# Attention of a routed ViT layer on one core: diagonal mask and mean over heads formed in PSUM, dots moved out by ScalarE, engine loops unrolled

## The edit

- TensorE starts each PSUM bank of the dots with one matmul of constants (`mask_l` times `mask_r`, fp32r) that writes the diagonal's large negative value, 252 and 216 columns wide. The 48 dots matmuls then add to that, where each of them started its own region before.
- 12 further matmuls for a pair, over all 128 partitions of q and k (two heads at once), add up the sum over heads in 36 extra columns of the first bank.
- ScalarE moves dots and sum out with two activations (`dots_out`), a pair ahead, into one of two buffers. VectorE's `negated_dots`, its reduce over heads and the small operation that made the mean are gone.
- The loops of the engines over pairs are written out; the last load of expert weights also waits for the dots buffer that now lies in its region.

```diff
             def dots(s):
                 if s == 0:
-                    pe.wait_ge(s_cleared, 1)
+                    pe.wait_ge(mask_set, 2)
                 wait(pe, d_ev, s)
+                for odd in range(2):
+                    k = slice(64 * odd, 64 * odd + N)
+                    w = (HP + 1 - odd) * N
+                    nc.tensor.matmul(ps[:, 4 + odd, 0:w], mask_l[k, :], mask_r[k, 0:w], start=True, stop=False,
+                                     skip_group_check=True)
                 for m in range(HP):
                     for b in range(2):
                         c0 = s * PT + b * N
                         for odd in range(2):
                             o = 64 * odd
-                            mm = nc.tensor.matmul(ps[64 * b:64 * b + N, 4 + odd, m * N:(m + 1) * N],
-                                                  qT[o:o + 64, m, c0:c0 + N], kT[o:o + 64, m, c0:c0 + N],
-                                                  start=True, stop=True)
+                            nc.tensor.matmul(ps[64 * b:64 * b + N, 4 + odd, m * N:(m + 1) * N],
+                                             qT[o:o + 64, m, c0:c0 + N], kT[o:o + 64, m, c0:c0 + N],
+                                             start=False, stop=False, skip_group_check=True)
+                for m in range(HP):
+                    for b in range(2):
+                        c0 = s * PT + b * N
+                        mm = nc.tensor.matmul(ps[64 * b:64 * b + N, 4, HP * N:HP * N + N],
+                                              qT[:, m, c0:c0 + N], kT[:, m, c0:c0 + N],
+                                              start=False, stop=(m == HP - 1), skip_group_check=True)
                 mm.then_inc(s_mm, 1)
...
-            def negated_dots(s):
...
-                nc.vector.tensor_tensor(
-                    out=dd.rearrange("p (o m) n -> p o m n", o=2)[:, :, :, ::-1],
-                    in0=ps[:, 4:6, 0:HP * N].rearrange("p o (m n) -> p o m n", m=HP),
-                    in1=const("diag").unsqueeze(1).unsqueeze(1).broadcast_to([P, 2, HP, N]), op=ALU.add)\
-                    .then_inc(d_ev, 1)
...
-                nc.vector.tensor_reduce(sraw[:, 0, :], dd.rearrange("p h n -> p n h"), axis=AX.X,
-                                        op=ALU.add).then_inc(se_sum, 1)
...
-                nc.vector.scalar_tensor_tensor(out=se[:, 0, :], in0=sraw[:, 0, :], scalar=-1.0 / HEADS,
-                                               in1=const("diag_out"), op0=ALU.mult, op1=ALU.add)\
-                    .then_inc(se_done, 1)
...
+            for s in range(2, PAIRS):
+                row_sums(s - 2, s % 2)
+                inverses(s - 2)
+                largest(s, s % 2)
+                row_max(s - 1, 1 - s % 2)
+                drop(s, s % 2)
...
+            def dots_out(s):
+
+                act.wait_ge(s_mm, s + 1)
+                wait(act, dropped, s - 1)
+                wait(act, logit, s - 1)
+                nc.scalar.activation(dd[s % 2].rearrange("p (o m) n -> p o m n", o=2)[:, :, :, ::-1],
+                                     ps[:, 4:6, 0:HP * N].rearrange("p o (m n) -> p o m n", m=HP), ACT.Copy)
+                nc.scalar.activation(se[s % 2][:, 0, ::-1], ps[:, 4, HP * N:HP * N + N], ACT.Copy,
+                                     scale=-1.0 / HEADS).then_inc(d_ev, 1)
...
             def pair(s, par):
 
+                dots_out(s)
                 pT_out(s - 3)
                 exps(s - 2, par)
                 o_out(s - 3)
```

More of the change, by code:

```diff
@@ L66 @@
 _at = 0
-for _n, _w in (("ident", P), ("upper", P), ("diag", N), ("diag_out", N), ("tri", 64), ("iota", EXP),
+for _n, _w in (("ident", P), ("upper", P), ("mask_l", P), ("mask_r", HP * N + N), ("tri", 64), ("iota", EXP),
                ("steps", 8 * STEPS), ("group", 2 * TILES), ("spare", TT), ("token", TT), ("count", XL)):
@@ L84, in constants @@
         if p % 64 < N:
-            col("diag")[p, p % 64] = -BIG
-            col("diag_out")[p, N - 1 - p % 64] = -3 * BIG
+            col("mask_l")[[p % 64, p % 64 + 64], p] = 1
+            for m in range(HP):
+                col("mask_r")[p, m * N + p % 64] = -BIG
+            col("mask_r")[p, HP * N + p % 64] = 2 * HEADS * BIG
     col("tri")[:] = np.tril(np.ones((8, 8))).reshape(-1)
@@ L131, in build @@
         with nc.sbuf_tensor("wq_high", [P, 6 * INNER], fp22) as wq_high_all:
-            pass
+            with nc.sbuf_tensor("dots1", [P, HEADS, N], fp32) as dots1:
+                with nc.sbuf_tensor("mask_left", [P, P], fp22) as mask_l:
+                    with nc.sbuf_tensor("mask_right", [P, HP * N + N], fp22) as mask_r:
+                        pass
         region_experts = sb("region_experts", [P, A_W])
@@ L218, in build @@
         vv = [take2(INNER, "p (h d) -> p h d", h=HEADS) for _ in range(2)]
-        dd = take2(HEADS * N, "p (h n) -> p h n", h=HEADS)
+        dd = [take2(HEADS * N, "p (h n) -> p h n", h=HEADS), dots1]
         rr = [take2(HEADS * N, "p (h n) -> p h n", h=HEADS) for _ in range(2)]
@@ L222, in build @@
         pT = take2(HEADS * PT, "p (h b n) -> p h b n", h=HEADS, b=2)
-        sraw = take2(N, "p (h n) -> p h n", h=1)
         mx = take2(HEADS * 8, "p (h n) -> p h n", h=HEADS)
-        se = take2(N, "p (h n) -> p h n", h=1)
+        se = [take2(N, "p (h n) -> p h n", h=1) for _ in range(2)]
         rowm = take2(HEADS, "p (h n) -> p h n", h=HEADS)
@@ L304, in build @@
             "common_high_weights", "common_low_weights", "xn_high", "xn_low", "common_up_in", "common_down_in"))
-        h_done, h_out_b, s_cleared = sem("h_done"), sem("h_with_b_out"), sem("dots_banks_cleared")
+        h_done, h_out_b, mask_set = sem("h_done"), sem("h_with_b_out"), sem("mask_set")
         ln_chain, ve_done, rl_done, hn_done, hT_mm, hT_ev = (sem(n) for n in (
@@ L311, in build @@
             "qk_ev", "v_ev", "dots_ev", "pT_ev", "oT_ev"))
-        top8, dropped, se_sum, se_done, logit, rmax, shifted, expd, summed, invd, probs = (sem(n) for n in (
-            "top8", "dropped", "se_sum", "se_done", "logits_ready", "row_max", "shifted", "exp_done",
+        top8, dropped, logit, rmax, shifted, expd, summed, invd, probs = (sem(n) for n in (
+            "top8", "dropped", "logits_ready", "row_max", "shifted", "exp_done",
             "row_sum", "row_inv", "probs_ready"))
@@ L380, in _ @@
             sp.wait_ge(v_mm, PAIRS)
+            sp.wait_ge(s_mm, PAIRS)
+            sp.wait_ge(dropped, PAIRS)
             sp.dma_start(w1a[0:DH, 0:COMMON], w1[0:DH, 1:EXP]).then_inc(w1_in, 16)
@@ L861, in _, with largest @@
                                     op=ALU.add).then_inc(h_out_b, 1)
-            dve.wait_ge(hT_low, 4)
-            nc.vector.memset(ps[:, 4:6, 0:HP * N], 0.0).then_inc(s_cleared, 1)
-            def negated_dots(s):
-                dve.wait_ge(s_mm, s + 1)
+            def largest(s, par):
+                dve.wait_ge(d_ev, s + 1)
                 wait(dve, dropped, s)
-                nc.vector.tensor_tensor(
-                    out=dd.rearrange("p (o m) n -> p o m n", o=2)[:, :, :, ::-1],
-                    in0=ps[:, 4:6, 0:HP * N].rearrange("p o (m n) -> p o m n", m=HP),
-                    in1=const("diag").unsqueeze(1).unsqueeze(1).broadcast_to([P, 2, HP, N]), op=ALU.add)\
-                    .then_inc(d_ev, 1)
-            def select(s):
-                dve.wait_ge(d_ev, s + 1)
-                nc.vector.tensor_reduce(sraw[:, 0, :], dd.rearrange("p h n -> p n h"), axis=AX.X,
-                                        op=ALU.add).then_inc(se_sum, 1)
                 for g in range(HEADS):
-                    ins = nc.vector.max(out=mx[:, g, :], in_=dd[:, g, :])
+                    ins = nc.vector.max(out=mx[:, g, :], in_=dd[par][:, g, :])
                 ins.then_inc(top8, 1)
             def drop(s, par):
-                dve.wait_ge(se_sum, s + 1)
                 dve.wait_ge(top8, s + 1)
-                nc.vector.scalar_tensor_tensor(out=se[:, 0, :], in0=sraw[:, 0, :], scalar=-1.0 / HEADS,
-                                               in1=const("diag_out"), op0=ALU.mult, op1=ALU.add)\
-                    .then_inc(se_done, 1)
+                wait(dve, logit, s - 1)
                 for g in range(HEADS):
                     ins = nc.vector.match_replace(out=rr[par][:, g, :], in_to_replace=mx[:, g, :],
-                                                  in_values=dd[:, g, :], imm_value=BIG)
+                                                  in_values=dd[par][:, g, :], imm_value=BIG)
                 ins.then_inc(dropped, 1)
@@ L900, in row_max @@
                 dve.wait_ge(logit, s + 1)
+                wait(dve, shifted, s)
                 nc.vector.tensor_reduce(rowm[:, :, 0:1], rr[par], axis=AX.X, op=ALU.max).then_inc(rmax, 1)
@@ L905, in row_sums, with inverses @@
                 nc.vector.tensor_reduce(sums[:, :, 0:1], ee[par], axis=AX.X, op=ALU.add).then_inc(summed, 1)
+            def inverses(s):
                 dve.wait_ge(summed, s + 1)
@@ L908, in row_sums @@
```

(38 more changed lines are left out.)

## The program it belongs to

```python
dots = einsum('bhid,bhjd->bhij', q, k) * scale        # n = 36
se   = dots.mean(axis=1, keepdims=True)               # mean over the 12 heads
dots = where(eye(n), -inf, dots)                      # diagonal out
keep = the 27 largest of the 36 of each row           # top_k
dots = where(keep, dots, -inf) + se
attn = softmax(dots, axis=-1)
out  = einsum('bhij,bhjd->bhid', attn, v)             # then @ w_out + b_out
```

## The kernel as it stood

| | before |
|---|---|
| time, median of 3 | 217.36 us (217.36 to 221.9) |
| span of the profiled execution | 215.8 us |
| PE (TensorE matmul) busy | 176.9 us, 82% |
| DVE (VectorE) busy | 141.0 us, 65% |
| ACT (ScalarE) busy | 67.3 us, 31% |
| POOL (GpSimd) busy | 69.8 us, 32% |
| chain that ended last: PE / DVE / DMA / POOL | 57% / 23% / 8% / 4% |

### Profiler output for the unedited kernel

The page is one execution under the profiler, slowest core; times in us unless marked ns, Lnnn a source line. Parts: engine busy times, 40 slices in busy tenths (PEclk is TensorE's granted clock), DMA queues, the critical chain, the costliest instruction groups (busy, mean ns, idle before and its releaser), DMA issues.

```text
span 215.8 us, 4795 instructions
## 1 busy us (share of the span) xinstructions
PE 176.9 (82%) x1759; PEld 137.7 (64%) x1759; DVE 141.0 (65%) x566; ACT 67.3 (31%) x126; POOL 69.8 (32%) x76
## 2 busy tenths in 40 slices
PE   0016664999999999888899989899799999999970
PEld 0012224997999977676688978797665555665660
DVE  0569995656555989999999866778223565555340
ACT  0007813401455434664445362641001310111100
POOL 4000940032100255656754212028200344333441
PEclk9999575899999999999999999999999999999997
DMA  5999998000799890000002960001260211210120
GB/s 131 245 238 255 271 233 265 13 2 0 192 299 244 342 434 39 2 3 6 0 3 73 214 153 0 3 2 50 70 181 24 58 48 43 57 37 20 40 55 18
DMA packets 8203, 23.52 MB, mean 109 GB/s; under 512 B 2978, under 2 KB 5741, under 8 KB 7765
## 3 DMA queue, kind: packets, MB, share of 16 engines
q1 hardware_dynamic: 7190, 21.21, 36.6%
q0 software_dynamic: 992, 2.02, 3.6%
HBM read 20.31 MB, written 2.91 MB: 108 GB/s over the span
## 4 chain that ended last, share of the span: by engine, by line
PE 57%; DVE 23%; DMA 8%; issue 5%; POOL 4%; SPq 1%; ACT 1%; POOLq 1%; DVEq 0%
PE ps L681 10%; PE ps L493 9%; PE ps L463 7%; PE ps L704 6%; DVE region_tokenizer L786 6%; DMA region_tokenizer<-xk_dram 5%; PE ps L575 5%; DVE work L895 4%; PE ps L525 3%; POOL xg_scratch L1351 3%; PE ps L506 3%; PE ps L693 3%; DVE work L884 2%; PE ps L724 2%; PE ps L516 2%
## 5 line engine op out<-in xcount | busy, mean ns | idle before, releaser
L681 PE MATMUL ps<-region_experts,work 96*64 (+1 forms) x64 | 22.4, 492 | 0.1
L683 PE MATMUL ps<-second_up_w,work 96*64 96x384 f32 (+1 forms) x64 | 22.4, 492 | 0.0
L1260 ACT ACTIVATE work<-ps 128x768 f32<-128x768 f32 x8 | 6.5, 812 | 48.8 <-PE ps L683 48.8
L463 PE MATMUL ps<-region_tokenizer 120*128 120x192 f32 (+1 forms) x80 | 16.1, 360 | 5.0 <-DVE region_tokenizer L786 5.0
L463 PEld LDWEIGHTS ps<-region_tokenizer 120*128 120x128 f32 (+1 forms) x80 | 14.3, 202 | 6.3 <-issue 6.0
L704 PE MATMUL ps<-region_experts,work 128*64 x96 | 17.0, 329 | 0.5 <-DVE work L1095 0.5
L706 PE MATMUL ps<-second_down_w,work 128*64 128x192 f32 x96 | 17.1, 329 | 0.0
L1360 POOL DMA_INDIRECT work<-acc_scratch,row_i x8 | 10.4, 1297 | 17.6 <-DMA out_dram<-work 15.5
L895 DVE MATCH_REPLACE8 work<-work 128x36 f32<-128x36 f32 x96 | 15.9, 176 | 0.0
L1368 POOL DMA_INDIRECT out_dram<-work,row_i x8 | 7.9, 990 | 23.8 <-DVE work L1104 21.2
L506 PE MATMUL ps<-cst,pblk 128*72 128x128 f32 x96 | 12.0, 274 | 4.4 <-POOL pblk L1321 4.4
(11 more groups left out here) (168 smaller groups left out, 446.2 us busy)
## 6 DMA issues: line engine op xcount, KB each, us to landing
region_experts<-w_dram SPq DMA_DIRECT2D x2, 2304.0 KB
region_experts<-w_dram SPq DMA_DIRECT2D x1, 4608.0 KB, 26.5
region_tokenizer<-pk_dram SPq DMA_DIRECT2D x5, 576.0 KB, 16.3
region_tokenizer<-xk_dram SPq DMA_DIRECT2D x4, 540.0 KB, 7.9
wq_s<-wqkv_dram SPq DMA_DIRECT2D x1, 1728.0 KB, 22.4
xg_scratch<-work SPq DMA_DIRECT2D x2, 388.0 KB
work<-xg_scratch SPq DMA_DIRECT2D x8, 96.0 KB, 2.0
wo_s<-wout_dram SPq DMA_DIRECT2D x1, 576.0 KB, 21.1
```

What stands on the lines that cost most here:

```text
L463: mm = nc.tensor.matmul(ps[0:rows(t), PROJ_BANK[t], 0:D], xc[0:ROWS, s, t * P:t * P + rows(t)], weff[0:ROWS, s, :], start=(s == 0), stop=( ...
L681: nc.tensor.matmul(ps[0:GS, c, 0:384], xT[par][0:n, k, 0:GS], w[0:n, bass.ds(e, 1), cols], start=(k == 0), stop=(k == 1))
L683: mm = nc.tensor.matmul(ps[GS:P, c, 0:384], xT[par][0:n, k, GS:P], wb1[par][0:n, k, cols], start=(k == 0), stop=(k == 1))
```

## Timing with the edit

Slower: a run takes 1.9% more time than it did.

The changed kernel took 222.25 us (median of 4, 221.11 to 224.84) beside 219.63 us for the kernel before, timed in the same session. The ratio is 1.0194 with a 95% interval of 1.0152 to 1.0235: slower by about 2%, or 4.2 us of 217.36; whether by more or less than 2% the interval leaves open. The ratio leaves disturbed executions of both kernels out, so it is not the ratio of the two medians. The forecast was 218.6 us, at most 222.0.

The account below looks back on a forecast made before the run. The prediction took VectorE to bound the middle rounds and TensorE the parts on either side. From 217.36 us, +2.4 us for pairs 0 to 2 less 1.2 us in the rounds behind gave about +1.2: 218.6 us, range 215.8 to 222.0.

Parts of the forecast that it names:

- VectorE paces the middle rounds: Middle rounds of the attention: VectorE is busy 5.99 us of a 6.23 us round, TensorE 5.17 us.
- TensorE the parts on either side: Projections with the first dots, and the attention's end: TensorE is the limit, at the end busy 20.37 of 21.00 us.
- VectorE's round falls to about 4.5 us: Middle rounds: without the 0.61 us move, 0.89 us reduce and a small operation per pair, VectorE stops being the limit.
- the ring: Middle rounds: probabilities pass transposes, ScalarE, exponential, sums and POOL before the next transposes, so part of TensorE's wait stays; unsized.
- 0.8 us of TensorE a pair: Every pair: two mask matmuls add 0.2 us, twelve whole-height matmuls 0.6 us, taken from 0.15 to 1.3 us.
- The forecast's case for clearly slower: All pairs: slow added matmuls take 1.6 us or more each pair, 12.8 less 4.4 us, near 225.5 us; chance 0.15.
- +2.4 us up to pair 2: Pairs 0 to 2: 0.8 us of added matmuls a pair falls where TensorE has no slack, +2.4 us.
- The rounds behind come out 1.2 us ahead: Five rounds after pair 2: TensorE's shorter wait outweighs the 4.0 us added, gaining 1.2 us.
- the whole bound: Five rounds after pair 2: at most TensorE's wait for the probabilities, 4.4 us in five waits, can be given back.
- What follows the attention keeps its length: Part behind the attention: its length was claimed to stay the same.
- The two mis-sized terms: Pairs 0 to 2 at +2.4 us, and the five rounds behind at 1.2 us ahead.

## Afterwards

### Why the prediction missed

The main cause: fourteen matmuls added to each pair lie on TensorE's own path, 0.85 us a pair (mask 0.30, sums over heads 0.55). To compare, take the stretch of TensorE's chain from the first projection of q and k to the last piece of the output projection, which holds the whole change: 72.95 us before, 75.95 us after. With the added matmuls taken out (but for pair 0's mask), and all else of the change kept, it fell to 71.72 us, and the kernel ran at 0.996 of the time before. So the matmuls, with a stop of TensorE that goes with them, cost 4.2 us, and all the rest of the change gives back 1.2 us: +3.0 us.

Point by point:

- *VectorE paces the middle rounds, TensorE the parts on either side, and VectorE's round falls to about 4.5 us.* Right: VectorE was busy for 4.4 to 4.5 us of a round after the change. But there was a second limit not far below the first. With no matmuls added, the rounds fell from 6.0 to 6.2 us to 5.4 to 5.9, while VectorE was busy for 3.9 to 5.0 of them: the ring of transposes, ScalarE's move, exponential, row sums, POOL's products and the next transposes took over at 5.38 us. The forecast named the ring but put no number on it.
- *0.8 us of TensorE a pair* (0.2 for the masks, 0.6 for the sums over heads). Near: 0.30 and 0.55, though 0.6 was a pick from a range of 0.15 to 1.3 us. The forecast's case for clearly slower, 1.6 us or more a pair, did not come true; its sum, 217.36 + 12.8 - 4.4, is 225.8 us and not 225.5.
- *+2.4 us up to pair 2, where TensorE has no slack.* The place was right, the size too small: up to the end of the dots of pair 2 the measured growth is 3.34 us. The matmuls of the three pairs are 2.55 of it; 0.73 us is a stop inside pair 1 (0.51 us of standing still, the rest slower steps around it), which the forecast had no term for.
- *The rounds behind come out 1.2 us ahead.* This is the step that failed by its own terms. The forecast allowed at most 4.4 us to be given back against 4.0 us added, which is 0.4 us ahead at best, and then wrote 1.2. Measured: 0.34 us ahead. Nearly the whole bound was given back (TensorE's wait for the probabilities fell from 4.4 to 0.4 us, all its idle time from 5.3 to 1.05), and 3.9 us of added work took its place.
- *What follows the attention keeps its length.* Right: 88.4 us behind the stretch, before and after.

The two mis-sized terms make +3.0 us in place of +1.2. With the added matmuls in the last five pairs alone they cost 1.35 us over the kernel without them, in the first three alone 3.26 us, 0.89 of it the stop inside pair 1: what was added is cheap where TensorE waits anyway, and is paid in full where it does not. That part of VectorE's relief had no worth left beside these matmuls: with the reduce over heads put back on VectorE (0.889 us a pair), the span stayed at 219.0 us.

What stays open: the stretch grew by 3.0 us and the profiled span by 3.2 us (1.5%), while the timed ratio says 1.94%, or 4.2 us, with 1.52% as the lower end of its interval. No row accounts for the last 1.0 us. Parts that the change does not touch can move by more than that from one execution to another: in the profile with the added matmuls in the first three pairs alone, 3.4 us went ahead of the attention, where TensorE had a granted clock of 0.60 from 40 to 50 us and the changed kernel had 1.00. Whether the change has a part in that was not tested.

### What to carry to other kernels

Work moved onto the engine that is the limit on both sides of a stage is paid in full there, however idle that engine is within the stage; price it stretch by stretch. Before an engine is relieved, find the next limit behind it: walk the ring of dependencies once around and compare its length with the round. And when a forecast has a bound for what can be given back, the sum may not use more than the bound.

### What the runs showed of the hardware

In the changed kernel TensorE stops inside pair 1's added matmuls with nothing to wait for, and the stop sits at a fixed place in its instruction stream. The timeline of the changed kernel, and below it that of the kernel with its sums over heads issued twice (start us, us, engine, line, what, count, idle before; L551 are the dots, L557 the sums):

```profile
73.93 0.40 PE L557 MATMUL ps<-kT,qT 128*36 128x36 f32 x10
74.84 0.44 PE L557 MATMUL ps<-kT,qT 128*36 128x36 f32 x14 [0.51 <-issue]
```

```profile
73.79 0.53 PE L551 MATMUL ps<-kT,qT 64*36 64x36 f32 x34
75.12 0.34 PE L551 MATMUL ps<-kT,qT 64*36 64x36 f32 x14 [0.79 <-issue]
```

Counting the trace's matmul records of masks, dots and sums (two for each product of dots and sums), the changed kernel has 74 in pair 0 and 2 + 48 + 10 in pair 1 ahead of the gap; the other has 98 and 2 + 34. Both are 134. It is the same with the added matmuls in pairs 0 to 2 alone (a gap of 0.89 us) and with the reduce over heads put back on VectorE (0.78 us). Where the sums and all but one pair's masks are gone, the same place in the stream comes some 4 us later, between projection matmuls of 384 columns and the dots of pair 2, and no gap shows.

The packed traces also hold the transfers of the queue that the profile's page lists as "q8 instruction", 16 KB each. In the changed kernel one of them ran from 72.49 to 73.60 us; the gap began 0.73 us after its end and closed 1.24 us after it. In the other three kernels with a gap it began 0.42 to 0.52 us after the end of that transfer and closed 1.22 to 1.31 us after it. Without the added matmuls TensorE came to the place 5.35 us after the end of the transfer. This fits instructions that arrive in blocks and can first run some 1.2 us after a block's transfer ends (an estimate from these four gaps). No run moved the transfer alone, so that is not proven, and why it was so late stays open.

The Trainium skill, in "Runtime: NRT & Kernel Launch", section "Instruction fetch mechanics", says that instructions come in blocks of 256 and that crossing a boundary is mostly hidden. The gap of 0.51 to 0.89 us, if it is that, is one that was not.

The 24 products of the dots, on quarters of the array, took 0.59 us, 25 ns each; the 12 sums over heads, of the same 36 columns on the full height, took 0.55 us, 46 ns each, and a second set issued right behind them 0.41 us, 34 ns each. So a product over twice the height took 1.4 to 1.9 times as long in this stream. The Trainium skill, in "TensorEngine Tiling (Array Packing)", section "Key Properties", has it that different tiles can run matmuls in parallel; the traces agree, with 25 beside 34 to 46 ns.
